# Second stage of a blur and dynamic-filter kernel: filters scaled from PSUM, residual added by GpSimd, rectifier inside ScalarE's row copies

### Which function is being tuned?

```python
# x: (8, 64, 256, 256) f32, the output of layer 0
sf = jnp.einsum('bchw,kc->bkhw', x, Ws) + bs[None, :, None, None]   # 9 taps for each pixel
m = sf.mean(axis=1, keepdims=True); s = sf.std(axis=1, keepdims=True, ddof=1)
sf = (sf - m) / (s + 1e-10) * STD_SPATIAL
pooled = x.mean(axis=(2, 3))
cf = jax.nn.relu(pooled @ W1.T + b1) @ W2.T + b2                     # 9 taps for each channel
cf = _filter_norm_channel(cf, std_ch, C).reshape(B, C, 9)
xp = jnp.pad(x, ((0, 0), (0, 0), (1, 1), (1, 1)))
out = jnp.zeros_like(x)
for t in range(9):
    u, v = (t // 3, t % 3)
    out = out + xp[:, :, u:u + H, v:v + W] * cf[:, :, t, None, None] * sf[:, t:t + 1, :, :]
out = jnp.where(out >= 0, out, 0.1 * out)
out = conv2d_3x3(out, Wc, padding='SAME') + bc[None, :, None, None]
return x + out
```

### What does the change do?

Three things move. VectorE's filter scaling reads `fx_ps` in PSUM instead of a copy in SBUF, the copy `fx` is gone from ScalarE, and `filters` waits for the scaling instead of the squaring. The residual addition `final` goes from VectorE to GpSimd, between its third and fourth summing step. The leaky rectifier (`lift` on ScalarE, `leaky` on GpSimd) is gone as operations of its own: `pair_rows` applies it with ScalarE's `Prelu` while it copies, and `summed` gets a second buffer.

```diff
-        suma_b, summed, leaked, lifted = (carve(512) for _ in range(4))
+        suma_b = carve(512)
+        summed = carve(2 * 512).rearrange("p (n f) -> p n f", n=2)
-        fx = carve(2 * 72).rearrange("p (n v t) -> p n v t", n=2, t=TAPS)
@@ TensorE, filters(k)
                 if k:
-                    pe.wait_ge(fq_done, k)
+                    pe.wait_ge(fnorm_done, k)
@@ ScalarE
             def filt_square(k):
                 act.wait_ge(fx_ready, k + 1)
-                if k >= 2:
-                    act.wait_ge(fnorm_done, k - 1)
-                act.activation(fx[:, k % 2].rearrange("p v t -> p (v t)"), fx_ps, ACT.Copy).then_inc(fx_done, 1)
                 if k:
                     act.wait_ge(fsum_done, k)
                 act.activation(fq, fx_ps, ACT.Square).then_inc(fq_done, 1)
-            def lift(k):
+            def pair_rows(k):
                 act.wait_ge(summed_done, k + 1)
-                if k:
-                    act.wait_ge(leaked_done, k)
-                act.activation(lifted, summed, ACT.Relu, scale=-0.9).then_inc(lifted_done, 1)
-
-            def pair_rows(k):
-                act.wait_ge(leaked_done, k + 1)
                 if k >= YSLOTS:
                     act.wait_ge(conv_ready, k - 3)
...
                         op = act.activation(y1[C * r:C * r + C, k % YSLOTS, s, 1:1 + W],
-                                            leaked[C * s:C * s + C, W * r:W * r + W], ACT.Copy)
+                                            summed[C * s:C * s + C, k % 2, W * r:W * r + W], ACT.Prelu, alpha=0.1)
...
-                if k >= 1:
-                    lift(k - 1)
@@ VectorE
-                dve.tensor_tensor(fn.rearrange("p (v t) -> p v t", t=TAPS), fx[:, k % 2],
+                dve.tensor_tensor(fn.rearrange("p (v t) -> p v t", t=TAPS), fx_ps.rearrange("p (v t) -> p v t", t=TAPS),
                                   frec.unsqueeze(2).to_broadcast([128, 8, TAPS]), ALU.mult)\
@@ VectorE, add_sums(k)
-                if k:
-                    dve.wait_ge(leaked_done, k)
-                dve.tensor_tensor(summed, sumb[:, :], suma[:, k % 2], ALU.add).then_inc(summed_done, 1)
+                if k >= 2:
+                    dve.wait_ge(y1_ready, k - 1)
+                dve.tensor_tensor(summed[:, k % 2], sumb[:, :], suma[:, k % 2], ALU.add).then_inc(summed_done, 1)
@@ VectorE, rounds
-                    if t == 5 and k >= 4:
-                        final(k - 3)
@@ GpSimd
-            def leaky(k):
-                pool.wait_ge(lifted_done, k + 1)
-                if k:
-                    pool.wait_ge(y1_ready, k)
-                pool.tensor_tensor(leaked, summed, lifted, ALU.add).then_inc(leaked_done, 1)
+            def final(k):
+                pool.wait_ge(conv_kept, k)
+                rows_out = stage[:, (k - 1) % 2, :].rearrange("p (r w) -> p r w", w=W)
+                pool.tensor_tensor(rows_out, rows_out, E[:, 2 * k:2 * k + 2, 1:1 + W], ALU.add).then_inc(out_done, 1)
...
                 sum_step(k, 1)
                 sum_step(k, 2)
-                if k:
-                    leaky(k - 1)
+                if k >= 4:
+                    final(k - 3)
                 sum_step(k, 3)
                 sum_step(k, 4)
-            leaky(NC1 - 1)
             pool.wait_ge(conv_ready, NO1 - 3)
-            pool.wait_ge(leaked_done, NC1)
+            pool.wait_ge(suma_done, (NPOOL - 1) * NC1)
             pool.memset(y1[C:2 * C, (NC1 - 1) % YSLOTS, 1, 1:1 + W], 0.0).then_inc(y1_edge, 1)
+            pool.wait_ge(y1_edge, 4)
+            for k in range(NO1 - 2, NO1 + 1):
+                final(k)
```

More of the change, by code:

```diff
@@ L228, in build @@
                              "sel_cf_done"))
-        fx_ready, fx_done, fq_done, fsum_done, fsd_done, feps_done, frec_done, fnorm_done = (
-            sem(n) for n in ("fx_ready", "fx_done", "fq_done", "fsum_done", "fsd_done", "feps_done",
+        fx_ready, fq_done, fsum_done, fsd_done, feps_done, frec_done, fnorm_done = (
+            sem(n) for n in ("fx_ready", "fq_done", "fsum_done", "fsd_done", "feps_done",
                              "frec_done", "fnorm_done"))
@@ L235, in build @@
             sem(n) for n in ("spread_ready", "prod_done", "suma_done", "sumb_done", "summed_done"))
-        lifted_done, leaked_done, y1_ready, y1_edge = (
-            sem(n) for n in ("lifted_done", "leaked_done", "y1_ready", "y1_edge"))
+        y1_ready, y1_edge = sem("y1_ready"), sem("y1_edge")
         conv_ready, conv_kept, out_done = (sem(n) for n in ("conv_ready", "conv_kept", "out_done"))
@@ L730, in _ @@
             keep_conv(NO1 - 2)
-            lift(NC1 - 1)
             keep_conv(NO1 - 1)
@@ L1118, in _ @@
             add_sums(NC1 - 1)
-            for k in range(NO1 - 2, NO1 + 1):
-                final(k)
         @block.gpsimd
```

### Where does the old version spend its time?

One profiled execution on the slowest core, in us unless ns is written; L12 is line 12 of the kernel. 1 busy time (PEld: TensorE's weight loads), 2 busy tenths in 40 slices (PEclk: granted clock), 3 DMA queues, 4 the chain that ended last, 5 costly groups with the idle time before them and its releaser, 6 DMA issues. The chain is left out here.

```text
span 1083.7 us, 18890 instructions; the slowest of 8 cores (1076.7 to 1083.7 us)
## 1 busy us (share of the span) xinstructions
PE 985.8 (91%) x6142; PEld 624.3 (58%) x6142; DVE 976.8 (90%) x1674; ACT 700.0 (65%) x1736; POOL 839.1 (77%) x741
## 2 busy tenths in 40 slices
PE   4999999999999986999899899899899899899996
PEld 4888888888888774444444444444444444444442
DVE  4799999889999877799999999999999999999994
ACT  1777777777777863466666666666666666666664
POOL 3377777777777864888888888888888888889994
PEclk9999999999999995599999999999999999999999
DMA  8322333223231210001101101101101101111112
GB/s 220 118 90 80 93 117 91 83 87 90 80 91 41 54 30 10 1 20 30 30 21 30 30 20 30 30 20 30 30 21 29 30 20 30 29 28 27 27 29 49
DMA packets 19501, 54.60 MB, mean 50 GB/s; under 512 B 3678, under 2 KB 4190, under 8 KB 17482
## 3 DMA queue, kind: packets, MB, share of 16 engines
q1 hardware_dynamic: 19114, 53.11, 18.4%
q10 hardware_dynamic: 288, 0.27, 0.1%
HBM read 36.33 MB, written 16.78 MB: 49 GB/s over the span
## 5 line engine op out<-in xcount | busy, mean ns | idle before, releaser
L481 PE MATMUL bank<-work,l1c 128*128 128x512 f32 x768 | 399.0, 602 | 1.1 <-ACT work L650 1.1
L1208 POOL TENSOR_TENSOR work<-work 128x512 f32<-128x512 f32 x260 | 344.9, 1337 | 55.3 <-DVE work L941 55.2
L941 DVE TENSOR_TENSOR work<-bank,image 128x512 f32<-128x512 f32 x520 | 338.3, 670 | 6.7 <-PE bank L466 6.7
L416 PE MATMUL bank<-work 128*64 128x128 f32 (+1 forms) x2304 | 268.3, 267 | 0.8 <-DVE work L825 0.8
L466 PE MATMUL bank<-work,sel_sf 108*128 108x512 bf16 x585 | 207.7, 394 | 48.1 <-DVE work L941 25.5
L416 PEld LDWEIGHTS bank<-work 128*64 128x64 f32 x2304 | 229.6, 137 | 18.1 <-issue 1.3
L650 ACT ACTIVATE work<-work 64x256 f32<-64x256 f32 x258 | 107.7, 418 | 163.9 <-POOL work L1214 161.7
L466 PEld LDWEIGHTS bank<-work,sel_sf 108*128 108x128 bf16 x585 | 57.6, 99 | 231.1 <-DVE work L941 130.7
L481 PEld LDWEIGHTS bank<-work,l1c 128*128 128x128 f32 x768 | 142.9, 193 | 44.7 <-issue 18.7
L574 ACT ACTIVATE work<-work 128x1024 f32<-128x1024 f32 x128 | 134.3, 1049 | 51.0 <-DVE work L816 49.1
L1148 POOL TENSOR_TENSOR work<-l0c,work 128x1024 f32<-128x1024 f32 x45 | 106.2, 2361 | 30.8 <-PE bank L416 28.9
(11 more groups left out here) (119 smaller groups left out, 1358.1 us busy)
## 6 DMA issues: line engine op xcount, KB each, us to landing
out<-work SPq DMA_DIRECT2D x128, 128.0 KB, 2.4
image<-in_x SPq DMA_DIRECT2D x14, 1024.0 KB, 7.4
work<-in_xt SPq DMA_DIRECT2D x51, 256.0 KB, 3.5
work<-in_xt SPq DMA_DIRECT2D x17, 288.0 KB, 5.2
image<-in_x SPq DMA_DIRECT2D x4, 256.0 KB, 7.2
work<-in_x SPq DMA_DIRECT2D x1, 1024.0 KB, 7.5
l1c<-in_l_const SPq DMA_DIRECT2D x1, 596.5 KB
image<-image SPq DMA_DIRECT2D x2, 128.0 KB, 2.4
```

What stands on the lines that cost most here:

```text
L416: mm = pe.matmul(low_ps[m % 2][C * s:C * s + C, out_lo:out_hi], xt_sb[:, NG * q + j, s, :], moving[:, lo:hi], start=(j == 0), stop=(j == N ...
L481: mm = pe.matmul(conv_ps[k % 2][:, :], wconv_sb[:, t, :], y1[:, (k - 1 + pair) % YSLOTS, :, dx:dx + W], start=(t == 0), stop=(t == CTAPS - 1))
L941: dve.tensor_tensor(dst.rearrange("p (r w) -> p r w", w=W), spread_ps[t % 3][:, :].rearrange("p (r w) -> p r w", w=W), E[:, r0:r0 + 2, dx: ...
L1208: pool.tensor_tensor(acc, products[0], products[1], ALU.add).then_inc(suma_done, 1)
```

### What were the times without the change?

| What | before |
|---|---|
| median of 3 runs | 1088.04 us (1086.57 to 1092.17) |
| profiled execution, span of its slowest core | 1083.7 us (all cores 1076.7 to 1083.7) |
| TensorE matmul busy | 985.8 us (91%) |
| VectorE busy | 976.8 us (90%) |
| ScalarE busy | 700.0 us (65%) |
| GpSimd busy | 839.1 us (77%) |
| second stage | from about 440 us to the end |

### What was predicted before the run?

VectorE was taken to bound the second stage at 10.0 us a round, then TensorE at 9.1: 0.9 us times about 62 rounds gives 56 us, from 1088 to 1032 us, 8 in 10 between 1008 and 1058.

### Faster or slower?

Faster: a run takes 6.4% less time than it did.

| | before | after |
|---|---|---|
| median | 1087.30 us (1086.14 to 1092.17) | 1018.8 us (1016.65 to 1020.27, and one at 1128.50) |
| ratio, 95% interval | | 0.9361 (0.9332 to 0.9391) |
| profiled execution, slowest core | 1083.7 us | 1015.5 us (all cores 1006.2 to 1015.5) |
| first 430 us (the first stage, not changed): TensorE busy | 393.83 us | 390.70 us |

What follows compares the result with a forecast made beforehand.

Steps and rivals of the forecast that it cites:

- VectorE bounds the stage: Second stage, 600 to 1000 us: VectorE was said to bound, busy 192.82 of 200 us, 9.6 us a round.
- The two operations with only SBUF operands wait for GpSimd: VectorE's residual addition (1147 ns) and filter scaling (1255 ns) seemed slow from waiting for GpSimd; a like-sized reduction took 218 ns.
- VectorE saves 2.2 us a round: Second stage: 1.15 us from the residual addition plus 1.0 from the filter scaling, bringing VectorE down to 7.4 us a round.
- The rectifier's departure: GpSimd swaps the leaky addition for the residual one, about 1.27 us, so its 8.6 us change little; ScalarE loses two operations.
- TensorE bounds next: After the change TensorE was to bound the second stage, busy 9.1 us a round, with GpSimd close behind at 8.4.
- 9.1 us a round with stalls: Expected second-stage round, some stalls remaining from single-buffer handovers; 8.7 us if packed tighter (1007), 9.6 with more waits (1063).
- The ways to the other side: Late release of the filters' PSUM bank, or ScalarE switching functions: rounds up to 10.2 us would give 1100 us; slower 0.04.
- TensorE's refill waiting for the scaling: The filters' PSUM bank is released only by the scaling, behind tap 7, just before TensorE refills it; might hold rounds up.
- Nor did ScalarE switch: ScalarE's new function might stop it for switching between that and the square root; part of the 10.2 us round, 1100 us case.

### Why was the prediction right in size and partly wrong in its reasons?

**The cause of the gain.** The change took 1087.3 us to 1018.8. Before, VectorE's stream set the second stage at a mean of 10.0 us a round and lost three stretches: 1.03 us a round in the filter scaling (1255 ns against 222), 0.53 us in the residual addition (1200 against 674 ns), both held while GpSimd ran, and 0.42 us of waiting for squares that ScalarE made late, since it had stood 2.5 us waiting for the leaky addition. The change takes all three away, and VectorE's residual addition itself, until TensorE bounds the round at 8.8 us. The largest single part is ScalarE's wait: with ScalarE's row copies merely made one round later, and no engine's work changed, the kernel took 1041.4 us, a ratio of 0.9554, where the whole change gives 0.9361. The rectifier moved into the copies did the same and gave 1032.6 us.

The kernel before shows this by itself. Its rounds are not alike. In every second one ScalarE also normalises a piece of the image (L696, 1.25 us), and only there, with that on top of the 2.5 us wait, are the squares late; VectorE waits 0.90 us, and the residual addition behind takes 1.72 us:

```profile
796.37 1.25 ACT L696 ACTIVATE image<-image,cols 128x1024 f32<-128x1024 f32 x1
...
800.97 0.23 DVE L914 TENSOR_REDUCE work<-work 128x8 f32<-128x72 f32 x1 [0.90 <-ACT work L600]
...
801.71 1.72 DVE L964 TENSOR_TENSOR work<-work,image 128x512 f32<-128x512 f32 x1
...
811.19 0.21 DVE L914 TENSOR_REDUCE work<-work 128x8 f32<-128x72 f32 x1
...
811.92 0.67 DVE L964 TENSOR_TENSOR work<-work,image 128x512 f32<-128x512 f32 x1
```

The last piece is normalised at 938.79 us. From 954 us on no square is late, every residual addition takes 0.67 to 0.68 us, VectorE is busy all the time, and the round falls from 10.17 to 9.16 us in the unchanged kernel, to what it is with the row copies shifted or the rectifier moved:

```profile
954.00:1050.00 96.00, 94.09 (x365) 46.13 (x363) 96.00 (x168) 62.01 (x166) 89.69 (x84) 1.00 0.13 31
```

ScalarE's wait of 2.56 us is still in each of these rounds. So in this kernel it cost time only together with the normalisation.

**VectorE bounds the stage: right.** It was busy 192.82 of 200 us, and in the kernel with the rectifier alone moved 200.00 of 200. The 7 us in which it was not are the late squares, 0.90 us in each of eight rounds, and on them the prediction was silent.

**The two operations with only SBUF operands wait for GpSimd: right.** The strongest evidence is the same scaling in the same form at other moments. The median was 1255 ns in the kernel before, yet its first four took 222 to 234. The timeline of that kernel (start us, us) has one of them just ahead of GpSimd's addition, and, late in the stage, one just behind its start:

```profile
437.34 0.22 DVE L925 TENSOR_TENSOR work<-work 128x72 f32<-128x72 f32 x1
437.37 1.32 POOL L1214 TENSOR_TENSOR work<-work 128x512 f32<-128x512 f32 x1
...
1047.71 1.26 POOL L1214 TENSOR_TENSOR work<-work 128x512 f32<-128x512 f32 x1
1047.81 1.26 DVE L925 TENSOR_TENSOR work<-work 128x72 f32<-128x72 f32 x1
```

Begun 0.03 us ahead it took 0.22 us; begun 0.10 us behind it took 1.26 us and ended 0.10 us after GpSimd's addition had. In the kernel with the rectifier moved and an unneeded addition given to GpSimd it began just ahead of GpSimd's and took 244 ns. In the kernel after with the scaling put back on SBUF it began in the middle of one, took 0.67 us, and ended 0.09 us after it:

```profile
807.02 1.18 POOL L1194 TENSOR_TENSOR work<-work,image 128x512 f32<-128x512 f32 x1
...
807.62 0.67 DVE L915 TENSOR_TENSOR work<-work 128x72 f32<-128x72 f32 x1
```

GpSimd is held in its turn: its summing additions averaged 1335 ns with both operations on VectorE, and 1271 ns in the kernel after. The Trainium skill's GPSIMD Engine Reference, in its Key points, says that GpSimd shares its SBUF interfaces with VectorE and that VectorE instructions with two SBUF inputs contend with it. By that rule the trace agrees, with 1255 ns against 222; a PSUM operand ended it, at 222.

**VectorE saves 2.2 us a round: overstated, and each share depends on the others.** Its busy time fell from 9.6 to 8.0 us a round (181.52 of 200 us at 8.8 a round), not to 7.4. An estimated 0.15 us of the difference is that its twelve products and sums took longer (the products 684 ns against 670); the rest was not traced. It did not matter, as TensorE was the bound by then. The scaling from PSUM gave 36 us alone (1050.5) but nothing on top of the other two: with only this part left out the kernel took 1013.7 us, and cores of like clock took 1006 to 1009 us with it and without it. The move of the residual addition gave 27 us alone (1060.2) and 11 us as the last part (1029.8 without it).

**The rectifier's departure was treated only as room on GpSimd: this is the step that failed.** The prediction gave VectorE's stream no gain from it, and done alone it was the largest of the three parts, 54 us, more than the scaling's 36 or the residual addition's 27. The wait was on the page before, where ScalarE stood idle 163.9 us ahead of its row copies, most of it for the leaky addition:

```profile
L650 ACT ACTIVATE work<-work 64x256 f32<-64x256 f32 x258 | 107.7, 418 | 163.9 <-POOL work L1214 161.7
```

Behind them in ScalarE's stream stand the squares that VectorE waited for. The forecast did not suffer, since all three parts are in the change and TensorE stops the gain at 8.8 us whichever part brings VectorE below that. That the other two parts alone would have fallen short was not run. It can be estimated: with only the residual addition moved, GpSimd, still with the leaky addition, was busy 193 of 200 us at 9.5 us a round, which is 9.1 us of work and would bound the round there.

**TensorE bounds next: right; 9.1 us a round with stalls: too high.** It is 8.8 us. TensorE was busy 200.00 of 200 us from 600 to 800 us, and its spread matmuls waited 1.1 us in 400. With one convolution matmul a round left out, the kernel took 982.5 us, 0.57 us less for each. GpSimd needed 7.9 us a round, not 8.4, as the residual addition took it 1180 ns and none of its additions was held any more. The forecast of 1032 us came out 13 us too high; its own sum with 8.8 us a round gives 1014. That sum took 62 rounds of 10.0 us, where most were 10.17 and the last ones 9.16, which nearly cancels.

**The ways to the other side did not come.** TensorE's refill waiting for the scaling does not show in its waits. The rectifying copy took ScalarE 413 ns against 418 for the plain one. Nor did ScalarE switch: both traces have the same two table loads of 1283 ns (`ACT_TABLE_LOAD`), ahead of the second stage's rounds and none in them. The Trainium skill's page ScalarE activation tables: per-element evaluation and per-set limits, in What a function is on this engine, says that with the same operands the instruction costs the same whichever table is read; by that rule the trace agrees, with 413 against 418.

**What stays open.** The kernel after had a lower clock on more cores than the one without the scaling from PSUM: from 440 to 600 us its slowest core was granted 0.94, the other's 0.98, and it took 4 to 5 us longer. Whether the scaling from PSUM makes TensorE stay at half clock longer, or this is chance, wasn't tried. The low figure is not its mark alone: in the same stretch the slowest core was granted 0.95 in the kernel before, and 0.94 in the kernels with only the residual addition moved, with the row copies shifted, and with the rectifier moved and GpSimd given an unneeded addition, none of which scales from PSUM.

### What carries over to other kernels?

When one engine bounds a round, look for what holds it from outside: an operation with only SBUF operands that takes 1.25 us for 72 elements, and a long in-order wait on an engine that is busy only 65% of the time. Such a wait can stand in another engine's stream, ahead of the instruction that the bound engine needs; moving that one block of copies by a round gave 48 us here. Look at two or more rounds one after the other, and at the last ones: a mean of 10.0 us hid that every second round lost 0.90 us to late squares and 1.05 us in the residual addition, and that the last ones ran at 9.16 us. Parts of a change that remove the same kind of wait don't add up (36, 27 and 54 us alone here, 69 us together): do each alone and leave each out, and see which engine bounds once they are gone.

### What did the runs show of the hardware that was not expected?

More work on GpSimd made the kernel faster: 1020.4 us with an unneeded addition of 1.1 us a round, 1032.6 without it. It moved GpSimd's additions in time so that VectorE's scaling fell just ahead of one (244 ns) and not into one (1262 ns). The cost of this contention is set by which of the two starts first, so taking it from one operation can move it to another: with the rectifier moved, the scaling reading PSUM and the residual addition back on VectorE, the latter took 1232 ns, where it had taken 674 while the scaling waited. It can go the other way too: with nothing changed but the scaling reading PSUM, the residual addition fell from 1200 to 682 ns.
